# Reordering TensorE's work within a step of the first attention

**Trace summary.** The page is one execution under the profiler, slowest core; times in us unless marked ns, Lnnn a source line. Parts: engine busy times, 40 slices in busy tenths (PEclk is TensorE's granted clock), DMA queues, the critical chain, the costliest instruction groups (busy, mean ns, idle before and its releaser), DMA issues. The chain is left out here.

```text
span 2696.7 us, 35818 instructions
## 1 busy us (share of the span) xinstructions
PE 2519.3 (93%) x12212; PEld 1693.6 (63%) x12212; DVE 1738.9 (64%) x3811; ACT 1112.5 (41%) x2809; POOL 1023.9 (38%) x757
## 2 busy tenths in 40 slices
PE   6899999999599999997879999969999889999998
PEld 3444444443288888886656777657777656557886
DVE  6677676665245555555538999839999823335886
ACT  1246555555232323231316777707776711111111
POOL 2348677775311111110006767615444410002442
PEclk9989999999899999999889999989999999999999
DMA  4721221203300000000212100010000088873101
GB/s 174 242 48 37 43 55 25 56 13 102 125 24 16 16 16 16 16 1 17 92 49 75 44 21 21 21 47 17 17 9 9 1 310 294 292 288 92 48 24 63
DMA packets 153639, 193.64 MB, mean 72 GB/s; under 512 B 52622, under 2 KB 98702, under 8 KB 153088
## 3 DMA queue, kind: packets, MB, share of 16 engines
q1 hardware_dynamic: 141952, 178.90, 20.8%
q0 software_dynamic: 11520, 12.64, 1.5%
HBM read 161.95 MB, written 54.53 MB: 80 GB/s over the span
## 5 line engine op out<-in xcount | busy, mean ns | idle before, releaser
L725 DVE TENSOR_REDUCE neg<-bank 128x1 fp32r<-128x1024 f32 x256 | 300.7, 1213 | 147.0 <-PE bank L629 146.6
L775 ACT ACTIVATE probs<-bank 128x512 f32<-128x512 f32 x512 | 289.4, 596 | 254.0 <-PE bank L639 237.4
L569 POOL TENSOR_TENSOR probs<-probs 128x1024 f32<-128x1024 f32 x128 | 301.9, 2382 | 172.3 <-PE bank L648 172.3
L1567 POOL TENSOR_SCALAR mix<-mix,sm 128x256 f32<-128x256 f32 (+1 forms) x256 | 232.5, 918 | 174.9 <-DVE sm L1464 174.4
L1507 ACT ACTIVATE ms<-ms,sm 128x256 f32<-128x256 f32 (+1 forms) x512 | 247.6, 486 | 94.4 <-DVE sm L1435 93.5
L639 PE MATMUL bank<-q_parts,k_parts 97*128 97x512 f32 x512 | 203.3, 444 | 1.7 <-ACT probs L775 0.7
L947 POOL TENSOR_TENSOR up_lo<-up_raw,up_hi 128x1024 fp32r<-128x1024 f32 x16 | 46.1, 2904 | 401.0 <-ACT up_hi L937 401.0
L1435 DVE CUSTOM_DVE_ANT_0 ms<-bank,misc 128x256 f32<-128x256 f32 (+1 forms) x512 | 184.8, 400 | 2.3
L629 PE MATMUL bank<-k_parts,q_parts 96*128 96x512 f32 x512 | 176.7, 434 | 6.9 <-DVE neg L725 5.0
L639 PEld LDWEIGHTS bank<-q_parts,k_parts 97*128 97x128 f32 x512 | 87.1, 189 | 146.1 <-ACT probs L775 124.2
L1017 DVE TENSOR_TENSOR hid<-bank,sg 128x512 f32<-128x512 f32 x64 | 44.3, 692 | 180.1 <-ACT sg L967 180.1
(11 more groups left out here) (225 smaller groups left out, 5900.9 us busy)
## 6 DMA issues: line engine op xcount, KB each, us to landing
ewg<-in_L_ffn_Wg_dram SPq DMA_DIRECT2D x32, 704.0 KB, 6.8
ewu<-in_L_ffn_Wu_dram SPq DMA_DIRECT2D x32, 704.0 KB, 8.1
ewd<-in_L_ffn_Wd_dram SPq DMA_DIRECT2D x32, 512.0 KB, 5.3
q_parts<-qk_dram SPq DMA_DIRECT2D x48, 256.0 KB, 4.4
up_raw<-in_L_ffn_W_dram SPq DMA_DIRECT2D x16, 512.0 KB, 4.1
ewd<-in_L_ffn_Wd_dram SPq DMA_DIRECT2D x32, 192.0 KB, 5.5
qk_dram<-qk_hi SPq DMA_DIRECT2D x20, 256.0 KB, 2.2
qk_dram<-qk_lo SPq DMA_DIRECT2D x20, 256.0 KB, 2.0
```

What stands on the lines that cost most here:

```text
L569: pool.tensor_tensor(probs[:, even, half, :], probs[:, even, half, :], probs[:, odd, half, :], ALU.add).then_inc(S["paired"], 1)
L725: dve.tensor_reduce(neg[:, U % HPT, q:q + 1], bank[:, 2 * (n % 2):2 * (n % 2) + 2, :], AX.XY, ALU.max, negate=True).then_inc(S["max"], 1)
L775: act.activation(probs[:, s % BUFS, j, :], bank[:, 4 + j % 2, :], ACT.Exp, scale=scale).then_inc(S["exps"], 1)
L1567: pool.tensor_scalar(mix[:, p % 2, h, 0:w], mix[:, p % 2, h, 0:w], sm[:, p % 3, 8 + h:9 + h], None, ALU.mult).then_inc(S["probs"], 1)
```

**Old kernel.**

- time, median of 3 runs: 2696.87 us (2694.24 to 2699.04)
- profiled execution, its own time: 2698.5 us
- its span: 2696.7 us
- 350 to 450 us of the span: PE, ACT, DVE, POOL busy: 99.72, 63.17, 71.62, 85.66 us
- the same stretch, granted TensorE clock: 1.00 of full speed

**Computes.**

```python
xn = _layernorm(x, axis=-1)
x = x + attn0(xn) + ffn0(xn)
# attn0, with Qr and Kr after the rotary embedding:
scores = jnp.einsum('bhqd,bhkd->bhqk', Qr, Kr) / HEAD_DIM ** 0.5
weights = jax.nn.softmax(scores, axis=-1)
out = jnp.einsum('bhqk,bhkd->bhqd', weights, V_rep)
return out.transpose(0, 2, 1, 3).reshape(b, s, d) @ W_o
```

**Change tried.**

`peaks(n)` comes ahead of the first score instead of behind it, and `sums` comes ahead of `values` in the middle of the step instead of behind the fourth score. No operation, wait or buffer is added or taken away.

```diff
                         projects = cc and V % QT0 == 1 and 2 <= s < 2 + SUBS
-                        score(V, s, 0)
                         if not projects:
                             peaks(n)
+                        score(V, s, 0)
                         score(V, s, 1)
                         if projects:
                             wait(pe, S["max"], min(n, SLOTS0) - 1)
                             project(cc - 1, s - 2, 0)
+                        if s % 2 and N > 1:
+                            sums(N // 2 - 1)
                         if N:
                             values((N - 1) // QB, (N - 1) % QB)
                         score(V, s, 2)
                         score(V, s, 3)
-                        if s % 2 and N > 1:
-                            sums(N // 2 - 1)
                         if projects:
                             wait(pe, S["added"], (cc - 1) * SUBS + s - 1)
                             peaks(n)
```

**After the run.** The kernel needs nearly the same time, 0.49% less.

The changed kernel takes 2684.64 us (2680.54 to 2685.76) against 2696.87 before: ratio 0.9951, 95% interval 0.9938 to 0.9964, so faster by 12 us. The profiled execution took 2685.38 us, and its span is 2683.6 us.

A forecast was written before the change was run, and what follows sets the result against it. TensorE was nearest to a bound, with only half the steps at its own pace. Two steps at 7.53 us instead of 7.60, 64 times, gain 4 us; GpSimd waits return about 1: 2694 us, within 2683 to 2704.

The forecast's parts named there:

- the likeliest outcome: Whole kernel: a time within 0.2% of before, chance 0.45, against 0.35 for faster and 0.20 for slower by over 0.2%.
- the 4 in the sum: Two steps of TensorE take 7.53 us instead of 7.60; 0.07 us x 64 gives 4 us of gain.
- the 1 in the sum: Sums that now and then wait for GpSimd give back about 1 us.
- would wait for the second score's exponential: Both stretches wait for ScalarE one exponential later: 3.33 + 3.33 + 0.87 = 7.53 us for two steps.
- the sums leave a place where they hid exponentials: Sums filled TensorE's wait for ScalarE in the 4.27 us stretch; moved, they no longer do.
- bringing the narrow groups: Sums beside values save one narrow-wide switch: 0.1 to 0.15 us of a group's 0.99 us on TensorE.
- GpSimd setting the pace: Additions of 4.76 us start later, must end sooner; 0.15 us wait in 64 rounds gives 2706 us; slower: chance 0.20.

**Why the prediction was near and its terms were not.**

The main cause: `peaks` ahead of the first `score` fill the time in which TensorE waited for ScalarE's exponentials. Moved alone, the peaks made the kernel 12 us faster by the medians (2686.26 us, against 2698.11 for the kernel before, measured again beside it). `Sums` beside `values` are worth 3 us alone (2694.93 us). The two together would be worth 26 us if GpSimd kept up: with GpSimd's mixing of the feed-forward matrix cut to 8 of 128 columns the changed kernel takes 2671.12 us. As it is, 13.5 us of that is given back, and 12 us remain (2684.64 us), hardly more than the peaks give alone.

The line of the kernel before that shows the wait which the peaks fill: the weight load of a first score, in a stretch without sums, after 0.41 us of waiting for ScalarE.

```profile
393.60 0.19 PEld L639 LDWEIGHTS bank<-q_parts,k_parts 97*128 97x128 f32 x1 [0.41 <-ACT probs L775]
```

Stretches are counted from the third score of one step to the third score of the next; a round is two of them, one with sums and one without.

- That the change would make the kernel a little faster, 2694 us within 2683 to 2704: the way was right, and 2684.64 lies near the range's lower end. The forecast gain was 3 us, the measured one 12, and the likeliest outcome was put within 0.2% where 0.49% was measured. That the time fell inside the range is luck: about 26 us of gain against the 4 in the sum, and 13.5 us given back against the 1 in the sum, partly cancelled. Without the waits on GpSimd the time was 2671.12 us, outside the range.
- That both stretches, the step with sums and the one without, would wait for the second score's exponential, so that one without sums stays at 3.33 us: this step failed. It took 0.62 us for each exponential by dividing a merged row of four (2.50 us). The row held the third and the fourth score's exponentials, which follow each other at 0.5 us (392.95 and 393.45), and then two of the next step that came singly (394.14 and 394.85), 0.1 us of idle time before each. So the fourth score's exponential, for which the second score of the next step waits, ended at 394.04, not at 394.18. The second score's weight load began 1.77 us after the third score because the peaks and the first score, which had waited 0.41 us for ScalarE, lay ahead of it in TensorE's order, and not because ScalarE was late. With the peaks first it begins at 1.67 us, waits 0.21 us there, and the next third score follows 1.43 us later instead of 1.56: 3.10 us. So a wait at the second score is there, as forecast, but it is 0.21 us, against the first score's 0.41 us that goes.
- That the sums leave a place where they hid exponentials: right, but only in the old order of the peaks. Moved alone, the sums brought the wait to both stretches (0.42 us of the weight load in each), and two steps took 7.50 us, near the 7.53 that was forecast for both moves together; peaks alone 7.35; both 7.06, from 7.60. The parts save 0.10 and 0.25 alone and 0.54 together, since the peaks cover the wait that the sums leave behind.
- That bringing the narrow groups (the four `sums` and the four `values` matmuls, with 32 output columns each) together saves 0.1 to 0.15 us of filling and draining: right for the pair itself (0.88 + 0.97 = 1.85 us against 2 x 0.99), and missed for the wide matmuls around it. With the peaks moved already, the sums beside values gave 7.35 - 7.06 = 0.29 us, 0.13 of it in the pair; the rest falls on the wide run, which is no longer cut in two. The Trainium skill, page "TensorEngine Tiling (Array Packing)", section "Key Properties", says that "Changing tiling mode (not just tile) drains the TensorE"; the trace agrees so far as a round with one pair of switches fewer is 0.29 us shorter; no run shows by itself what a switch takes.
- That sums waiting for GpSimd give back about 1 us, and that GpSimd setting the pace was the strongest way to a slower kernel: the mechanism was right and the size was not. `Sums` come earlier in the step, `values`, for which GpSimd's addition waits, come later, and the round is shorter. The four direct waits cost 4 us. The larger loss, 9.4 us, was not foreseen: mixing that ends late held the store of the mixed columns back by up to 2.6 us, with it the next fetch of 1 MB and, behind that, the small transfers of the queries' maxima (the shifts) without which a turn's first scores cannot begin. Twice a turn began before its shifts had landed. The runs suggest that it takes both the late store and the shorter round: with the sums moved alone the store waited up to 2.6 us too, but the scores waited only 1.7 us in all for shifts, and the sums 0.5 us for GpSimd; with the peaks moved alone the store waited 1.4 us at most, and the scores 0.2 us. That GpSimd's mixing is at the root is shown by the lighter mixing: 13.5 us less in the changed kernel, no change in the kernel before (2698.21 us, ratio 1.0004, interval 0.9995 to 1.0014). That the time of the fetch adds to it is only argued: no run took the fetch away.

**What to carry to other kernels.**

Give TensorE independent work between a matmul and the one that needs its bank emptied, and count the wait by what is issued in order ahead of it: a wait at one instruction moves all behind it. Two moves that each seem small can be worth more together, when one covers the wait that the other opens. Before a round is shortened, see which engine's work fills it nearly (here GpSimd: 4.7 us of additions, 1.3 to 2.5 of mixing and at times 1.3 of normalising, in 7.06 us), and which transfers queue behind that engine.

**What was not expected of the hardware.**

In the changed kernel gaps of 2.55 and 1.94 us on TensorE were each followed by matmuls at half rate, that is at 1.2 instead of 2.4 GHz (granted clock 0.50 from 276 to 278 us and from 516 to 517); before them it had been nearly always busy, and the granted clock had been 1.00. The shorter gap:

```profile
512.45 0.47 PE L639 MATMUL bank<-q_parts,k_parts 97*128 97x512 f32 x1 [1.94 <-DMA q_parts<-neg]
```

The four gaps of 1.0 us were not followed by any. In the longer stall the lower clock cost 1.6 us in the sums and values alone (0.83 and 0.79), beside the wait itself.

A shift of 0.5 KB lands in 2.0 us (median over the changed kernel), but in up to 7.8 us behind the fetch of 1 MB, which itself took 10.3 us in this stretch. In the kernel before it took up to 6.6 us behind that fetch, and was waited for only 0.2 us in all. The Trainium skill, page "DMA: Bandwidth & Descriptors", section "Queues, rings and completion order", says that descriptors are consumed in ring order on each DMA engine; the trace agrees so far as the shifts issued behind the fetch landed late.
